# Two layers of gated cross attention: batch 1's queries and keys stacked ahead of batch 0's attention, with batch 0's maxima in one run

**Trace summary.** One profiled execution on the slowest core, in us unless ns is written; L12 is line 12 of the kernel. 1 busy time (PEld: TensorE's weight loads), 2 busy tenths in 40 slices (PEclk: granted clock), 3 DMA queues, 4 the chain that ended last, 5 costly groups with the idle time before them and its releaser, 6 DMA issues. The chain is left out here.

```text
span 1092.1 us, 26149 instructions
## 1 busy us (share of the span) xinstructions
PE 1029.8 (94%) x8522; PEld 706.0 (65%) x8522; DVE 875.0 (80%) x2218; ACT 794.0 (73%) x1731; POOL 699.0 (64%) x1348
## 2 busy tenths in 40 slices
PE   4799999999999999999999999999999967999994
PEld 3356666666666666666666666666666545888873
DVE  6767888878888878888887888888778765999996
ACT  3367777777777777777777777777777647999983
POOL 6556666666666666666666666666665214677776
PEclk8799999999999999999999999999999987999997
DMA  7775555655555556555556555555555210233232
GB/s 147 102 114 110 116 108 107 106 105 106 113 114 108 106 106 110 111 111 108 115 113 111 109 109 108 109 112 111 100 101 92 57 33 25 69 105 102 96 112 78
DMA packets 140906, 111.29 MB, mean 102 GB/s; under 512 B 15650, under 2 KB 136932, under 8 KB 140772
## 3 DMA queue, kind: packets, MB, share of 16 engines
q1 hardware_dynamic: 140068, 109.07, 49.6%
q10 hardware_dynamic: 704, 0.55, 0.3%
HBM read 30.33 MB, written 16.32 MB: 43 GB/s over the span
## 5 line engine op out<-in xcount | busy, mean ns | idle before, releaser
L932 DVE TENSOR_REDUCE neg<-ms_ps 128x1 f32<-128x376 f32 x1024 | 526.5, 544 | 160.1 <-PE ms_ps L692 154.3
L1022 ACT ACTIVATE probs<-st_ps 128x512 f32<-128x512 f32 x768 | 442.5, 603 | 25.2 <-PE st_ps L682 24.6
L692 PE MATMUL ms_ps<-qk 96*128 96x376 bf16 x1024 | 334.4, 327 | 11.6 <-DMA qk<-parts 5.7
L682 PE MATMUL st_ps<-qk 99*128 99x256 bf16 x1536 | 294.9, 274 | 0.7 <-DMA qk<-negT 0.7
L682 PEld LDWEIGHTS st_ps<-qk 99*128 99x128 bf16 x1536 | 133.7, 98 | 125.8 <-issue 41.4
L707 PE MATMUL pv_ps<-probs,v 128*32 128x256 f32 (+1 forms) x3072 | 194.4, 383 | 0.0
L730 PE MATMUL misc<-xnT,wqkvT 128*128 128x256 f32 x512 | 154.9, 386 | 1.7 <-DVE wqkvT L814 0.9
L692 PEld LDWEIGHTS ms_ps<-qk 96*128 96x128 bf16 x1024 | 98.8, 97 | 76.6 <-DVE neg L932 49.6
L707 PEld LDWEIGHTS pv_ps<-probs,v 128*32 128x32 f32 (+1 forms) x3072 | 96.1, 110 | 55.8 <-ACT probs L1022 12.3
L552 POOL TENSOR_SCALAR parts<-qk 128x632 bf16<-128x632 f32 x63 | 45.7, 725 | 125.1 <-ACT qk L1090 125.1
L730 PEld LDWEIGHTS misc<-xnT,wqkvT 128*128 128x128 f32 x512 | 92.1, 194 | 6.5 <-ACT qk L1070 1.8
(11 more groups left out here) (201 smaller groups left out, 1757.0 us busy)
## 6 DMA issues: line engine op xcount, KB each, us to landing
qk<-parts SPq DMA_DIRECT2D x253, 94.0 KB, 3.6
qk<-parts SPq DMA_DIRECT2D x128, 158.0 KB, 3.6
qk<-parts SPq DMA_DIRECT2D x256, 64.0 KB, 3.5
out_dram<-xn SPq DMA_DIRECT2D x32, 256.0 KB, 2.2
xs<-in_x SPq DMA_DIRECT2D x31, 256.0 KB, 2.9
cx<-in_ctx SPq DMA_DIRECT2D x32, 240.0 KB, 4.0
recurrence_input<-u_in SPq DMA_DIRECT2D x32, 120.0 KB, 2.8
plug<-plugs SPq DMA_DIRECT2D x32, 120.0 KB, 3.4
```

Source lines behind the costliest of these rows:

```text
L682: mm = pe.matmul(st_ps[u % SR][:, j * S:(j + 1) * S], k6[0:KM, r, h, k * P:(k + 1) * P], q6[0:KM, r, h, :], start=True, stop=True)
L692: pe.matmul(ms_ps[t][:, 0:KEYS], q6[0:KR, r, h % HU, t * P:(t + 1) * P], k6[0:KR, r, h % HU, 0:KEYS], start=True, stop=True).then_inc(s_ms, 1)
L932: dve.tensor_reduce(neg[:, m, t, h % HU:h % HU + 1], ms_ps[t][:, 0:KEYS], AX.X, ALU.max, negate=True).then_inc(s_red, 1)
L1022: act.activation(probs[:, u % PR, :], st_ps[u % SR][:, :], ACT.Exp).then_inc(s_exp, 1)
```

**Starting point.**

| what | value |
|---|---|
| time, median of three | 1093.32 us |
| the profiled execution | 1093.88 us, span 1092.1 us |
| PE, PEld | 1029.8 us (94%), 706.0 us (65%) |
| DVE, ACT, POOL | 875.0 us (80%), 794.0 us (73%), 699.0 us (64%) |
| PE busy in 20 to 30, 30 to 40, 40 to 50, 50 to 60 us | 3.49, 9.02, 8.52, 6.78 us |
| granted clock in the same stretches | 0.56, 0.76, 0.83, 0.83 |
| PE busy in 84 to 117 us | 33.00 us, granted clock 1.00 |

**Computes.**

```python
x = x + tanh(g_xattn[0]) * L0_xattn(layernorm(x), ctx)     # 16 heads; keys = 120 context + 256 own
x = x + tanh(g_ffn[0])   * L0_ffn(layernorm(x))            # ternary weights, one scale over all batches
x = x + tanh(g_xattn[1]) * L1_xattn(layernorm(x), ctx, patch_lens)   # gated recurrence gathered by cumsum(patch_lens)
x = x + tanh(g_ffn[1])   * L1_ffn(layernorm(x))            # int8 rows and weights

# L0_xattn
k = concatenate([extra_k, k], axis=2); v = concatenate([extra_v, v], axis=2)
attn = softmax(einsum('bhnd,bhmd->bhnm', q * D ** -0.5, k))
out = einsum('bhnm,bhmd->bhnd', attn, v) @ w_proj.T + b_proj
```

**Patch.**

- Iteration -1 takes no maxima in its first 12 steps, then three in each of two steps and two in each of ten (26 as before). The keys of batch 1 are made in steps 8 to 11 as before.
- GpSimd's iteration -1 has an order of its own: norm of batch 2, split of batch 1's first half, context rows of batch 0, split of batch 0's maxima, bias of batch 2, split of batch 1's second half. The other iterations make the context rows, the norm and so on in the old order, put in functions.
- The sync queue's iteration -1: store of the counts, stack of batch 1's first half, load of the counts, the context load, the store of the recurrence's input, the load of x, stack of the second half.
- Batch 0's first maxima rows go out on ScalarE's queue.
- The second memset of the ones under the keys moves from GpSimd in iteration -2 to VectorE, before the QKV weights.

Cut to these parts:

```diff
+        OPEN = 12
+        THREES = H * T - LEAD - 2 * (HS - OPEN)
...
+        def maxima_of(b, u):
+
+            if b == -1:
+                counts = [0] * OPEN + [3] * THREES + [2] * (HS - OPEN - THREES)
+                return [(1, j // T, j % T) for j in range(sum(counts[:u]), sum(counts[:u + 1]))]
             counts = [1, 1, 1, 2, 2, 1] * NG
...
-                if isinstance(b, int) and b == -1:
+                if b == -1:
                     sp.wait_ge(s_counts, 2)
                     sp.dma_start(count_dram.rearrange("b (h l) -> h b l", l=HEX), counts_sb[:, :, :]).then_inc(d_counts, 16)
-                    load_cx()
+                    stack(1, par, 0)
                     sp.wait_ge(d_counts, 16)
                     sp.dma_start(steps[:, 0, :], count_dram).then_inc(d_counts, 16)
-                    rows_0()
+                    load_cx()
+                    keep_input()
+                    load_x()
+                    stack(1, par, 1)
+                    return
...
             def keys_pad():
                 pool.memset(k6[0:KR, :, :, KEYS:KEYP], 0.0).then_inc(s_const, 1)
-                pool.wait_ge(s_const, 20)
-                pool.wait_ge(s_xb, 4)
-                pool.memset(k6_ones[:, KON // 2:, :], ONES_PAIR).then_inc(s_const, 1)
-                own_wait(pool, s_const, 21)
...
             def body(i, par):
                 b, opp = i * 2 + par, 1 - par
+                if b == -1:
+
+                    norm(2)
+                    split(-1, 0, i, par, opp)
+                    contexts(0, opp)
+                    split_neg(0, 0, b)
+                    add_bias(2)
+                    split(-1, 1, i, par, opp)
+                    return
...
                 for u in range(HS):
-                    first, *others = maxima_of(u)
+                    which = maxima_of(b, u)
                     if live(b):
                         scores_t(u)
-                    all_scores([first])
+                    all_scores(which[:1])
...
-                    all_scores(others)
+                    all_scores(which[1:])
...
             def weights_qkv():
 
+                dve.memset(k6_ones[:, KON // 2:, :], ONES_PAIR).then_inc(s_k6, 1)
                 dve.wait_ge(s_set_pe, 1)
...
                     if u == AT["neg0"] and live(b + 1):
                         neg_rows(b + 1, i + (par + 1) // 2, opp, 0)
+                        if b == -1:
+                            wait_taken(act, b, "neg0")
+                            act.dma_start(q6[KR:KM, 2 * opp, :, :], negT[:, 0, :]).then_inc(d_neg[2 * opp], 16)
```

More of the change, by code:

```diff
@@ L364, in own_wait_taken @@
             own_wait(e, s_free[JOBS[name][0]], job_no(b, name) + 1)
-        def maxima_of(u):
+        def maxima_of(b, u):
+            if b == -1:
+                counts = [0] * OPEN + [3] * THREES + [2] * (HS - OPEN - THREES)
+                return [(1, j // T, j % T) for j in range(sum(counts[:u]), sum(counts[:u + 1]))]
             counts = [1, 1, 1, 2, 2, 1] * NG
-            for j in range(sum(counts[:u]), sum(counts[:u + 1])):
-                yield (0, H - LEAD // T + j // T, j % T) if j < LEAD else (1, (j - LEAD) // T, j % T)
+            return [(0, H - LEAD // T + j // T, j % T) if j < LEAD else (1, (j - LEAD) // T, j % T)
+                    for j in range(sum(counts[:u]), sum(counts[:u + 1]))]
         def iterations(e, body, setup={}):
@@ L382, in flamingo_two_layers @@
         N_IOTA = 15
-        N_CONST = 21
+        N_CONST = 20
         N_W = 4
@@ L449, in body, with load_x, keep_input @@
                     sp.dma_start(q6[KR:KM, 2 * par + 1, :, :], negT[:, 1, :]).then_inc(d_neg[2 * par + 1], 16)
-                if live(b + 5):
+                def load_x():
                     sp.wait_ge(s_stat0, (b + 4) * 4)
                     sp.dma_start(xs[:, b + 5, :, :], x_rows[b + 5]).then_inc(d_x[opp], 16)
-                if live(b + 1):
-                    own_wait(sp, s_u, (b + 1) * 4 + 4)
+                def keep_input():
+                    sp.wait_ge(s_u, (b + 1) * 4 + 4)
                     sp.dma_start(input_dram[b + 1], u_in[0:NP, opp, :]).then_inc(d_dep[opp], 16)
+                if live(b + 5) and b != -1:
+                    load_x()
+                if live(b + 1) and b != -1:
+                    keep_input()
                 if isinstance(b, int) and b == 0:
@@ L558, in split, with contexts @@
                 pool.tensor_tensor(parts[:, m, 2, :], f, parts[:, m, 1, :], ALU.subtract).then_inc(s_split, 1)
+            def contexts(B, par):
+                c = B * 4
+                pool.wait_ge(s_csq, B + 1)
+                pool.tensor_scalar(csq[0:NP, 1:2], csq[0:NP, 0:1], 1.0 / CC, RMS_EPS, ALU.mult, ALU.add).then_inc(s_u, 1)
+                pool.wait_ge(s_u, c + 1)
+                pool.tensor_tensor(csq[0:NP, 2:3], csq[0:NP, 1:2], mhalf[0:NP, 0:1], ALU.pow).then_inc(s_u, 1)
+                pool.wait_ge(s_u, c + 2)
+                if live(B - 2):
+                    pool.wait_ge(d_dep[par], B // 2 * 16)
+                pool.tensor_scalar(u_in[0:NP, par, :], cx[0:NP, par, 0:C], 0.0, csq[0:NP, 2:3], ALU.add, ALU.mult).then_inc(s_u, 1)
+                pool.wait_ge(s_u, c + 3)
+                pool.tensor_tensor(u_in[0:NP, par, :], u_in[0:NP, par, :], ginit[0:NP, :], ALU.mult).then_inc(s_u, 1)
@@ new lines, in norm @@
+            def norm(B):
+                pool.wait_ge(s_stat0, (B + 1) * 4)
+                pool.tensor_scalar(rn0[:, 0, :], mv0[:, :, 1], 1.0, LN_EPS, ALU.mult, ALU.add).then_inc(s_rn0, 1)
+                pool.wait_ge(s_rn0, B * 3 + 1)
+                if live(B - 1):
+                    pool.wait_ge(s_xn, B * 2)
+                pool.tensor_tensor(rn0[:, 1, :], rn0[:, 0, :], mhalf[:, 0:T], ALU.pow).then_inc(s_rn0, 1)
+                pool.wait_ge(s_rn0, B * 3 + 2)
+                pool.tensor_tensor(rn0[:, 2, :], rn0[:, 1, :], mv0[:, :, 0], ALU.mult).then_inc(s_rn0, 1)
@@ new lines, in add_bias, with distances @@
+            def add_bias(B):
+                pool.wait_ge(s_xn, B * 2 + 2)
+                if B == 0:
+                    pool.wait_ge(s_bias, 2)
+                for t in range(T):
+                    pool.tensor_tensor(xs[:, B, t, :], xs[:, B, t, :], bias_p[:, :], ALU.add).then_inc(s_xb, 1)
+            def distances(b, i, par):
+                own_wait(pool, d_plug[par], i * 16 + 16)
+                pool.tensor_scalar(plug[0:NP, par, :], plug[0:NP, par, :], 1.0, iota_n[0:NP, :], ALU.mult, ALU.add).then_inc(s_dist, 1)
+                if live(b - 2):
+                    own_wait(pool, d_pow[par], (i - 1) * 16 + 16)
+                own_wait(pool, s_dist, b * 3 + 1)
+                pool.tensor_scalar(gath[0:NP, par, :], plug[0:NP, par, :], -1.0 - FAR, 0.0, ALU.mult, ALU.add).then_inc(s_dist, 1)
+                own_wait(pool, s_dist, b * 3 + 2)
+                pool.tensor_scalar(gath[0:NP, par, :], gath[0:NP, par, :], FAR * S, 0.0, ALU.min, ALU.max).then_inc(s_dist, 1)
+                own_wait(pool, s_dist, b * 3 + 3)
+                pool.tensor_tensor(gath[0:NP, par, :], gath[0:NP, par, :], plug[0:NP, par, :], ALU.add).then_inc(s_plug, 1)
@@ L560, in body, with row_norm @@
+            def row_norm(B):
+                own_wait(pool, s_x1, B * 6 + 4)
+                pool.tensor_copy(mv1[:, B * T:B * T + T], mvt[:, :, :]).then_inc(s_std, 1)
+                pool.tensor_scalar(rs[:, :], mvt[:, :, 1], 1.0, LN_EPS, ALU.mult, ALU.add).then_inc(s_std, 1)
+                own_wait(pool, s_std, B * 3 + 2)
+                pool.tensor_tensor(rs1[:, B * T:B * T + T], rs[:, :], mhalf[:, 0:T], ALU.pow).then_inc(s_std, 1)
             def body(i, par):
                 b, opp = i * 2 + par, 1 - par
+                if b == -1:
[6 more added lines that the diff above has]
+                    return
@@ L564, in body @@
                 if live(b + 1):
[L565 to L577, removed]
-                if live(b + 3):
[L579 to L590, removed]
+                    contexts(b + 1, opp)
+                if live(b + 3):
+                    norm(b + 3)
                 if live(b + 2):
@@ L593, in body @@
                 if live(b + 3):
[L594 to L599, removed]
+                    add_bias(b + 3)
                 if live(b + 1) and live(b):
@@ L604, in body @@
                 if live(b):
[L606 to L615, removed]
-                if live(b - 1):
[L618 to L622, removed]
+                    distances(b, i, par)
+                if live(b - 1):
+                    row_norm(b - 1)
             iterations(pool, body, {-3: values_pad, -2: keys_pad})
@@ L796, in padded @@
                 pe.wait_ge(s_wproj, 1)
-                pe.wait_ge(s_k6, 1)
+                pe.wait_ge(s_k6, 2)
                 pe.wait_ge(s_const, N_CONST)
@@ L952, in body @@
                 for u in range(HS):
-                    first, *others = maxima_of(u)
-                    maxima([first])
+                    which = maxima_of(b, u)
```

(3 more changed lines are left out.)

**Outcome.** The edit hardly moved the run time (-0.25%).

The changed kernel is a quarter of a per cent faster. Its median is 1092.14 us over 20 runs (1088.90 to 1096.31), beside 1094.24 us for the kernel before over 20 runs (1092.33 to 1097.19). The ratio is 0.9975, with a 95% interval of 0.9966 to 0.9985, so about 2.7 us (the medians themselves differ by 2.1). The forecast was 6.5 us. The profiled execution has a span of 1088.4 us, 3.7 us less than before.

A forecast was written before the change was run, and what follows sets the result against it. TensorE was taken as the steady-state limit, so bringing batch 0's attention forward shortens the whole. Batch 1's first score 5.1 us earlier plus about 1.4 us of half clock gave 6.5 us saved: 1086.8 us, range 1083.5 to 1090.8.

The forecast's parts named there:

- The run of 26 maxima begins at 30.8: Opening: after the counts product, last of q, two copies and eight k products, batch 0's maxima start 1.8 us later than before.
- off the path: Opening: the memset moved to VectorE and the row store on ScalarE's queue were claimed to cost no time.
- Alone it goes at VectorE's pace, 0.52 us each: Batch 0's run of 26 maxima: paced by VectorE at 8.30/16 us each, it takes 13.5 us and ends at 44.3.
- so attention begins near 44, some 3 us earlier: Batch 0's transposed scores, at 47.08 before, start once the run of maxima ends and its rows land.
- The rows of maxima ... land about then: Batch 0's maxima rows, split off during the run (sixteen done near 39), land about when the run ends, 44.3.
- The split of batch 1 ... is over by about 36: GpSimd's split of batch 1 takes 4.5 us, ending near 36; before, it ran from 41.81 to 46.26.
- no wait for them is left: Batch 1's stacked rows have landed by 43, so its first score, waiting until 55.31 before, no longer waits.
- VectorE's leading maxima and boundaries still take about 6.3 us: Between attention's start and batch 1's first score: about 6.3 us, putting that score near 50.2, 5.1 us saved.
- The half clock after it should mostly go too: After batch 1's first score: with the idle stretch gone, the half clock mostly goes, saving about 1.4 us.

**Why the prediction was wrong.**

The main cause of the measured gain is that batch 1's queries and keys are split and stacked before batch 0's attention begins. From the start of attention (the first transposed score) to the first large product with the values the kernel took 12.27 us before (47.08 to 59.35) and takes 7.20 after (49.05 to 56.25). Of these 5.07 us, 1.57 are the wait of batch 1's first score for its stacked rows, which is gone; 1.66 are the stretch behind that score, which ran at half clock before; and 1.84 lie between attention's start and that score, where VectorE's steps no longer meet GpSimd's split of batch 1. Attention itself begins 1.97 us later, which leaves 3.10.

With the stack of batch 1's first half alone put back to its late place the kernel took 1.0001 of the time of before (0.9983 to 1.0018), where the changed kernel takes 0.9975 (0.9966 to 0.9985): the gain needs the early stack. That run does not say what each part is worth. Only 1.10 us of its loss are the old wait; 1.70 us are a wait for batch 0's second rows of maxima, queued behind the late stack, that the kernel before did not have. The half clock did not come back with the wait (2.39 us from batch 1's first score to the product, 2.38 in the changed kernel), and VectorE's steps stayed short. No run put GpSimd's order back alone. So the end of the wait and of the half clock behind it came as forecast, the earlier start of attention did not, and the forecast of 6.5 us was more than twice the 2.7 us that were measured.

The forecast added up four parts. Forecast and trace, in us:

| part | forecast | measured |
|---|---|---|
| batch 0's first score, 29.04 before | 30.8 | 32.79 |
| from it to the first transposed score, 18.04 before | about 13.2 | 16.26 |
| from there to batch 1's first score, 8.23 before | about 6.2 | 4.82 |
| half clock after that (4.04 to the first large product with the values before) | 1.4 less | 2.38, so 1.66 less |
| saved | 6.5 | 3.10, of which 2.58 reach the end of the steady state |

Attention began 5.05 us later than forecast. The last two parts made 1.64 us of that good, 1.38 of it by steps of VectorE that became shorter, which the forecast did not expect: that the total is off by no more owes something to luck.

- "The run of 26 maxima begins at 30.8": 2.0 us too early. The step that failed first is that the memset, moved to VectorE, is off the path. It sits on VectorE ahead of the copies of the QKV weights, whose products waited 1.65 us instead of 0.91 for it; the key products of batch 0 started at 15.41 instead of 14.70, and all behind them moved. With the memset put where VectorE idles, that wait was 0.90 us; the kernel took 0.9961 of the time of before (0.9945 to 0.9976), which the noise does not part from the changed kernel's 0.9975. Behind the other 1.3 us is the clock: the one-hots that the counts product needs were done at 26.36, 0.71 later than forecast, and from there to the first score it took 6.43 us where 5.15 were forecast. The eight key products of batch 1 took 3.78 us at half clock, and 1.98 when TensorE had been kept busy before.
- "Alone it goes at VectorE's pace, 0.52 us each", "so attention begins near 44, some 3 us earlier": this is the step with the largest error, and its direction was wrong. Attention began at 49.05, 1.97 us later than before. The pace was taken from a stretch in which TensorE had its full clock for the most part. At half clock a pair of scores came every 1.14 us instead of 1.04, so the first 18 scores took 10.35 us instead of 9.4. Nor is the run alone to its end: the last eight scores have the products that make batch 1's values and the transposes of the maxima between them, and took 5.91 us instead of 4.2. A step with two scores and two of these products, which take 1.06 us at half clock and 0.60 at full, took 1.48. Before, the scores and the key products together had kept TensorE without a pause from 29 to 38 us, and its clock had risen at 35; now each pair of scores is followed by a short wait for VectorE (0.19 to 0.33 us), and the clock rose only at 48, after five microseconds without one. With products that nobody reads in these waits the run took 14.86 us instead of 16.26, but in two kernels without them whose clock happened to be full for three microseconds of the run it took 15.3 besides a wait at its end, and the time stayed the same (0.9974, 0.9963 to 0.9985). With more such products ahead of it the run began 2.3 us sooner, counted from the start of batch 0's key products, in both kernels that had them (one with the memset late as well), and each of these took 0.9958 (0.9944 to 0.9972).
- "The rows of maxima ... land about then": a limit close behind. In the changed kernel nothing waited for them. In five of the six other kernels TensorE did wait for them, 0.40 to 1.45 us: 0.90 us with the memset alone put late, and 1.11 us with all the added products, where they were issued at 41.55 and there at 46.79, while the DMA share was 1.13 (40 to 45 us). That the stack's transfers are what delays them is argued from that share. No kernel began attention before 46.79, so the forecast's start at 44 was not reached even where the key products had their full clock.
- "The split of batch 1 ... is over by about 36", "no wait for them is left": the split began only at 33.86 and was over at 38.32, but its rows were there in time; batch 1's first score waited for nothing.
- "VectorE's leading maxima and boundaries still take about 6.3 us" (batch 0's last six maxima and three short steps on the patch counts between them): too long, in the kernel's favour; it took 4.82 us to batch 1's first score. The three short steps took 1.15, 0.81 and 0.95 us before, while GpSimd was splitting batch 1, and 0.26, 0.67 and 0.27 after, when GpSimd had nothing to do; 1.71 us less. The Trainium skill, "SBUF — State Buffer", section "Who interferes with whom", says that VectorE and GpSimd lock a shared pair of ports against each other for a whole instruction, for the forms of VectorE's instructions that need it, while reductions never do. The traces agree: the reductions between these steps kept their 0.51 to 0.53 us, and with the stack alone put late, where GpSimd was idle at that time too, the steps again took 0.27, 0.67 and 0.27 us. No run put GpSimd's split back beside them.
- "The half clock after it should mostly go too": right, 1.66 us against 1.4. It is not tied to the wait for the stack alone: with the stack put late TensorE waited 1.68 us in all between attention's start and batch 1's first score and kept its clock, where it had waited 3.78 us before and lost it.
- The single run is needed so that the keys need not queue behind the scores: with the maxima spread as before and all else as changed the kernel took 1.0025 (1.0008 to 1.0042), as GpSimd began to split batch 1 at 40.83 instead of 33.86 and batch 0's maxima waited behind it. Whether the run brings time by itself was not tried.

How much of the shortfall the clock holds in the medians is known only roughly: the interval with all the added products overlaps that of the changed kernel by 0.0006, and the products in the run alone made no difference in the medians.

**What to carry to other kernels.**

When work is regrouped so that one engine's steps stand alone, do not take their pace from a stretch where other work filled TensorE's pauses: look up the granted clock of that stretch and ask what will keep it up. "Off the path" has to be read for the engine that an instruction moves to and the moment it moves to, not for the instruction. And when the transfers of a later stage are sent ahead, look at what then shares the DMA engines with them: here the gain needed the early stack, and the small store of batch 0's rows issued beside it was the next limit.

**What was not expected of the hardware.**

- TensorE's clock stayed at half through a long stretch in which it was mostly busy, with short waits: 4.1 to 4.6 of every 5 us from 30 to 45 us, at a granted clock of 0.50. The Trainium skill, "TensorE: Matmul & The Clock Gate", section "What's actually happening", says that the clock is set by how busy TensorE has been recently. In these rows the busy time alone does not tell the two levels apart: before, it was busy 4.08 of 5 us from 35 to 40 us at 1.00.
- The level in the run also changes between traces whose run is the same code. With the memset alone put late the clock was 0.97 from 31 to 34 us, and with the stack alone put late 0.97 from 33 to 36 us; both fell back to 0.50. In the changed kernel it was 0.50 throughout.
- Filling the waits did not hold the clock. With all the added products, and the memset early, it was full until 34 us, fell between 34 and 35, where TensorE was busy 3.91 us from 30 to 35, and stayed at 0.50 from 35 to 40 while TensorE was busy 4.59 of 5 us.
- The opening differs between traces. The first eight q products took 1.97 us before, after and in three of the experiments, and 3.40, 3.41 and 3.75 us in those with the maxima spread, the stack late, and the memset late with all the added products, though nothing ahead of them differs that could explain it. In the one with the stack late the rows show a granted clock of 0.50 for this stretch (13 to 16 us); in the two others they show 1.00, so why these were slow stays open.
- A store of 12 KB took 5.2 us from issue to the wait it ended (41.55 to 46.79, DMA share 1.13 from 40 to 45 us), where it took at most 2.7 before (44.4 to 47.08), when the DMA engines were nearly idle (a share of 0.01 from 44 to 46 us).
